# Two-layer attention and expert network: another order of the first loads and of the context keys

**Trace summary.** The page is one execution under the profiler, slowest core; times in us unless marked ns, Lnnn a source line. Parts: engine busy times, 40 slices in busy tenths (PEclk is TensorE's granted clock), DMA queues, the critical chain, the costliest instruction groups (busy, mean ns, idle before and its releaser), DMA issues. The chain is left out here.

```text
span 1401.2 us, 22564 instructions
## 1 busy us (share of the span) xinstructions
PE 1175.8 (84%) x6971; PEld 677.3 (48%) x6991; DVE 843.4 (60%) x2567; ACT 502.6 (36%) x1000; POOL 346.7 (25%) x540
## 2 busy tenths in 40 slices
PE   5269999999998599999999999477767459999993
PEld 4146666666664244444444444234434226666662
DVE  2266767676762577667667664467766635555554
ACT  2115555555555123323323322143333123333331
POOL 2323232423310000000000000334665633232321
PEclk9989999999999699999999999699888579999997
DMA  7976545444430998000000000011111111111115
GB/s 184 216 212 177 125 93 116 99 110 102 108 72 2 268 286 271 1 1 0 0 1 0 0 0 1 24 48 37 55 55 50 36 42 42 42 42 42 42 42 189
DMA packets 118160, 113.29 MB, mean 81 GB/s; under 512 B 14960, under 2 KB 109936, under 8 KB 115552
## 3 DMA queue, kind: packets, MB, share of 16 engines
q1 hardware_dynamic: 113728, 102.80, 29.2%
q0 software_dynamic: 4320, 9.12, 1.9%
HBM read 49.72 MB, written 54.69 MB: 75 GB/s over the span
## 5 line engine op out<-in xcount | busy, mean ns | idle before, releaser
L880 ACT ACTIVATE region<-bank 128x512 f32<-128x512 f32 x136 | 81.2, 597 | 237.6 <-PE bank L1648 237.5
L1224 DVE TENSOR_TENSOR region<-region,bank 128x512 f32<-128x512 f32 x136 | 93.5, 687 | 112.3 <-PE bank L1651 99.7
L846 ACT ACTIVATE region<-bank 128x512 f32<-128x512 f32 x256 | 139.1, 596 | 61.2 <-PE bank L1515 60.8
L1660 PE MATMUL bank<-region 128*128 128x512 f32 x272 | 140.6, 598 | 6.6 <-DVE region L1232 3.5
L1648 PE MATMUL bank<-region 128*128 128x512 f32 x272 | 140.9, 600 | 1.0 <-ACT region L871 0.8
L1651 PE MATMUL bank<-region 128*128 128x512 f32 x272 | 139.5, 594 | 0.0
L686 POOL TENSOR_SCALAR var_e<-mv 128x2 f32<-128x2 f32 (+1 forms) x40 | 8.9, 223 | 513.2 <-DVE mv L1009 513.2
L1054 DVE TENSOR_REDUCE nmax<-bank 128x2 f32<-128x512 f32 x128 | 88.1, 688 | 54.6 <-PE bank L1488 54.1
L776 POOL DMA_INDIRECT y_dram<-region,meta_i x71 | 68.0, 958 | 179.5 <-ACT region L967 176.1
L1417 DVE COPY region<-bank 128x512 f32<-128x512 f32 x71 | 49.1, 692 | 80.9 <-PE bank L1820 80.9
L1229 DVE TENSOR_TENSOR region<-region,bank 128x512 f32<-128x512 f32 x128 | 88.0, 688 | 13.0
(11 more groups left out here) (263 smaller groups left out, 2366.5 us busy)
## 6 DMA issues: line engine op xcount, KB each, us to landing
xs_dram<-yu SPq DMA_DIRECT2D x1, 17884.0 KB, 71.0
region<-own_q_scr SPq DMA_DIRECT2D x16, 768.0 KB, 5.9
region<-kc_scr SPq DMA_DIRECT2D x2, 3072.0 KB, 50.9
own_q_scr<-q_parts SPq DMA_DIRECT2D x32, 192.0 KB, 2.8
region<-own_k_scr SPq DMA_DIRECT2D x32, 192.0 KB, 5.6
region<-q_parts SPq DMA_DIRECT2D x96, 64.0 KB, 2.5
region<-xs_dram SPq DMA_DIRECT2D x71, 68.0 KB, 1.8
own_q_scr<-q_parts SPq DMA_DIRECT2D x32, 128.0 KB, 2.8
```

The lines of the kernel that those rows point to most:

```text
L846: act.activation(PR_OWN[u % 4][:, i, :], tr_ps[i][:, :], ACT.Exp, scale=SCALE).then_inc(O.probs[i], 1)
L880: act.activation(hid_s[:, slot, :], gate_ps[slot][:, :], ACT.Silu).then_inc(f.s_ready, 1)
L1224: dve.tensor_tensor(hid_t[:, slot, :], hid_s[:, slot, :], up_ps[slot][:, :], ALU.mult)\
L1660: pe.matmul(y_ps[:, :], w_down, hid_h[:, 1 - slot, :], start=(u == 1), stop=(u == units))\
```

**Starting point.**

| what | value |
|---|---|
| time, median of 3 | 1403.94 us |
| profiled execution, its own time | 1403.03 us |
| span of the profile | 1401.2 us |
| TensorE busy | 1175.8 us (84%) |
| VectorE busy | 843.4 us (60%) |
| ScalarE busy | 502.6 us (36%) |
| GpSimd busy | 346.7 us (25%) |
| mean granted TensorE clock | 0.938 of full speed |

**Reference program.**

```python
# x: (16, 256, 128) float32, ctx: (16, 64, 64) float32; 16 heads of 8
def attend0(h, ctx):                     # causal self attention + attention to the context
    q, k, v = heads(h @ Wq + bq), heads(h @ Wk + bk), heads(h @ Wv + bv)
    y = softmax(causal(q @ k.T * scale)) @ v
    qc = heads(h @ Wcq + bcq)
    kc, vc = heads(ctx @ Wck + bck), heads(ctx @ Wcv + bcv)
    y = y + softmax(qc @ kc.T * scale) @ vc
    return merge(y) @ Wp + bp
def attend1(h, ctx):                     # attention to the context alone
    q = heads(h @ Wq1.T)
    k, v = heads_kv(ctx @ Wkv1.T)
    return merge(softmax(q @ k.T * scale) @ v) @ Wo1.T
x = x + attend0(layernorm(x), ctx)
x = x + experts0(layernorm(x))           # 32 experts of 64, top 4 in groups, and a shared one
x = x + attend1(layernorm(x), ctx)
x = x + experts1(layernorm(x))           # 8 experts of 512, top 2
```

**Patch.** The loads that the first batch needs are issued first: on SyncE the context, its weights and the first batch's rows of `x` (a semaphore of their own), on ScalarE's queue four constants. The other constants and the rest of `x` follow, and what needs them waits for them later. The zeroing of two key buffers goes from GpSimd to VectorE. The first layer's context keys are cut, written and read back in two pieces: batches 0 to 3, written from ScalarE's queue, and batches 4 to 15, written by SyncE behind batch 0's stacks. The first layer's context values are made in slot (0, 0). The second layer's context keys and values are made ahead of the first feed-forward stage, around its first routing, and the keys are cut by GpSimd there.

```diff
@@ -71,8 +71,11 @@
 F_USES = 4 * NCH
-CONSTS = 16 * 18
+EARLY = 16 * 4
+CONSTS = 16 * 13
 SET_UP = 13
+KC_FLAT = 10
+KC_CUTS = [(0, 4), (4, B)]
...
         @block.sync
         def _(sp):
-            n = 0
-            for dst, name in ((identf[:, :], "c_identf"), (identb[:, :], "c_identb"), (keep[:, :], "c_keep"),
-                              (mask_nat[:, :, :], "c_mask_nat"), (mask_tr[:, :, :], "c_mask_tr"),
-                              (lower[:, :, :], "c_lower"), (sel0[:, :, :], "c_sel0"), (tri[:, :], "c_tri"), (ones[:, :], "c_ones"), (route_c[:, :], "c_route"),
-                              (bias_in[:, 0:6], "biases"), (w_att[0][:, :, :], "w_att0"),
-                              (w_att[1][:, :, :], "w_att1"), (w_ctx[:, :, :, :], "w_ctx"),
+            sp.dma_start(ctx_t[0:CC, :], t["ctx"]).then_inc(ctx_in, 16)
+            sp.dma_start(w_ctx[:, :, :, :], t["w_ctx"]).then_inc(ctx_in, 16)
+            sp.dma_start(X[:, 0:2, :], t["x"][:, 0:2, :]).then_inc(x0_in, 16)
+            for dst, name in ((identb[:, :], "c_identb"), (mask_nat[:, :, :], "c_mask_nat"), (mask_tr[:, :, :], "c_mask_tr")):
+                sp.dma_start(dst, t[name]).then_inc(consts_in, 16)
+            sp.dma_start(X[:, 2:NT, :], t["x"][:, 2:NT, :]).then_inc(x_in, 16)
+            for dst, name in ((lower[:, :, :], "c_lower"), (sel0[:, :, :], "c_sel0"), (tri[:, :], "c_tri"), (ones[:, :], "c_ones"),
+                              (route_c[:, :], "c_route"), (w_att[1][:, :, :], "w_att1"),
                               (w_router0[:, :], "w_router0"), (w_router1[:, :], "w_router1")):
                 sp.dma_start(dst, t[name]).then_inc(consts_in, 16)
             sp.dma_start(bp_row[:, :], t["bp"].partition_broadcast(P)).then_inc(consts_in, 16)
             sp.dma_start(router_bias[:, :], t["router_bias"].partition_broadcast(P)).then_inc(consts_in, 16)
-            sp.dma_start(ctx_t[0:CC, :], t["ctx"]).then_inc(ctx_in, 16)
-            sp.dma_start(X[:, :, :], t["x"]).then_inc(x_in, 16)
@@ -550,17 +558,11 @@
                 sp.wait_ge(O.kz_zeroed, k + 1)
                 key_tail(k).then_inc(O.kz_tails, 16)
-            def by_head(scr, s):
-
-                return scr.rearrange("(s r d) (j n) -> s (d j) r n", s=2, d=D, j=NJ)[s]
-
-            sp.wait_ge(kc_cut, 1)
-            for s in range(2):
-                rows = by_head(kc_scr[0], s)
-                for lo, hi, k in ((0, 3, 3), (3, 5, 2), (5, 6, 1)):
-                    sp.dma_start(rows[:, lo:hi, :], kc_parts[64 * s:64 * s + 64, 0:k, :]).then_inc(kc_written, 16)
-            sp.wait_ge(kc_written, 96)
-            sp.dma_start(KC[0:SROWS, :, :].rearrange("p j n -> p (j n)"), kc_scr[0]).then_inc(kc_in, 16)
+            def key_piece(i):
+
+                lo, hi = (2 * TC * x for x in KC_CUTS[i])
+                sp.wait_ge(kc_written, 96 * (i + 1))
+                sp.dma_start(KC[0:SROWS, :, lo:hi], kc_scr[0].rearrange("r (j n) -> r j n", j=NJ)[:, :, lo:hi]).then_inc(kc_in, 16)
             for s in range(OWN_FIRST, OWN_LAST + 1):
                 if alive(s):
@@ -587,6 +589,7 @@
                             sp.dma_start(rows[:, lo:hi, :], k_parts[64 * h:64 * h + 64, 0:k, :]).then_inc(O.k_written, 16)
                     if s == 0:
                         sp.wait_ge(O.kz_tails, 32)
+                        key_piece(0)
                     elif s == 2:
                         sp.wait_ge(O.last_zeroed, 1)
                         key_tail(2).then_inc(O.last_tail, 16)
@@ -600,12 +603,15 @@
                         sp.dma_start(KZ[s % 3][48 * h:48 * h + 48, :, h, :],
                                      own_k_scr[s % 2][48 * h:48 * h + 48, :].rearrange("p (j t) -> p j t", j=NJ))\
                           .then_inc(O.stack_in, 16)
-                if s == 1:
+                if s == 0:
                     sp.wait_ge(kc_cut, 2)
-                    rows = kc_scr[1].rearrange("(r q) (j n) -> (q j) r n", r=SLOTS, j=NJ)
-                    for lo, hi, k in ((0, 3, 3), (3, 5, 2), (5, 6, 1)):
-                        sp.dma_start(rows[:, lo:hi, :], kc_parts[:, 0:k, :]).then_inc(kc_written, 16)
+                    lo, hi = (2 * TC * x for x in KC_CUTS[1])
+                    for h in range(2):
+                        rows = by_head(kc_scr[0], h)
+                        for a, z, k in ((0, 3, 3), (3, 5, 2), (5, 6, 1)):
+                            sp.dma_start(rows[:, a:z, lo:hi], kc_parts[64 * h:64 * h + 64, 0:k, lo:hi]).then_inc(kc_written, 16)
+                    key_piece(1)
                 if s == 3:
                     sp.dma_start(w_gate0, t["w_gate0"]).then_inc(gu0_in, 16)
                     sp.dma_start(w_up0, t["w_up0"]).then_inc(gu0_in, 16)
@@ -616,8 +622,13 @@
             sp.wait_ge(S.yu_zeroed, 1)
             sp.dma_start(xs_dram.rearrange("(a p) c -> p a c", p=P),
                          yu[:, 0:ROW].unsqueeze(1).broadcast_to([P, E1 * NT + PADS, ROW])).then_inc(S.xs_filled, 16)
-            sp.wait_ge(kc_written, 144)
+            sp.wait_ge(kc_cut, 3)
+            rows = kc_scr[1].rearrange("(r q) (j n) -> (q j) r n", r=SLOTS, j=NJ)
+            for lo, hi, k in ((0, 3, 3), (3, 5, 2), (5, 6, 1)):
+                sp.dma_start(rows[:, lo:hi, :], kc_parts[:, 0:k, :]).then_inc(kc_written, 16)
+            sp.wait_ge(kc_written, 240)
             sp.dma_start(KC[0:SROWS, :, :].rearrange("p j n -> p (j n)"), kc_scr[1]).then_inc(kc_in, 16)
+            sp.wait_ge(vc_full, 8)
             sp.dma_start(w_gu_s, t["w_gu1"]).then_inc(w1_in, 16)
             sp.dma_start(w_dn_s, t["w_dn1"]).then_inc(w1_in, 16)
             sp.wait_ge(tails_in, 16)
@@ -665,8 +676,6 @@
                 done[0] += 1
                 pool.wait_ge(set_up, done[0])
-            for k in range(2):
-                pool.memset(KZ_F[k], 0.0).then_inc(O.kz_zeroed, 1)
             fill(neg_half[:, :], -0.5)
             for k in range(2):
                 fill(V[k][:, :, :, :], 0.0)
@@ -718,11 +726,13 @@
                     rsqrt(O, s + 1, 2)
                 if s == 0:
                     pool.wait_ge(kc_cut, 2)
+                    pool.wait_ge(consts_in, CONSTS)
+                    pool.wait_ge(x_in, 16)
                     pool.memset(KZ_F[2], 0.0).then_inc(O.last_zeroed, 1)
                 if alive(s - 1):
                     at_least(pool, O.pv_done, NJ * (s - 2))
-                    pool.wait_ge(vc_free, 8)
+                    pool.wait_ge(vc_free, 4)
                     spread_values(0, s - 1, (s - 1) % 2, O)
                 if alive(s - 3):
@@ -734,9 +744,19 @@
             pool.wait_ge(O.misc_free, len(OWN_ORDER))
             pool.memset(yu[:, :], 0.0).then_inc(S.yu_zeroed, 1)
             pool.wait_ge(S.yu_zeroed, 1)
-            with pool.Fori(0, NCH) as c:
+            rsqrt(F, 0, CT)
+            pool.wait_ge(kc_flat, KC_FLAT)
+            pool.tensor_copy(kc_parts[:, 0, :], kc_f).then_inc(kc_chain, 1)
+            pool.wait_ge(kc_chain, 7)
+            pool.tensor_tensor(kc_r, kc_f, kc_parts[:, 0, :], ALU.subtract).then_inc(kc_chain, 1)
+            pool.wait_ge(kc_chain, 8)
+            pool.tensor_copy(kc_parts[:, 1, :], kc_r).then_inc(kc_chain, 1)
+            pool.wait_ge(kc_chain, 9)
+            pool.tensor_tensor(kc_parts[:, 2, :], kc_r, kc_parts[:, 1, :], ALU.subtract).then_inc(kc_cut, 1)
+            with pool.Fori(1, NCH) as c:
                 rsqrt(F, c, CT)
+            pool.wait_ge(vc_free, 8)
             pool.wait_ge(F.misc_free, F_USES)
             for s in range(CTX_FIRST, CTX_LAST + 1):
                 if alive(s):
...
         @block.scalar
         def _(act):
-            act.wait_ge(consts_in, CONSTS)
+            for dst, name in ((identf[:, :], "c_identf"), (w_att[0][:, :, :], "w_att0"), (bias_in[:, 0:6], "biases"),
+                              (keep[:, :], "c_keep")):
+                act.dma_start(dst, t[name]).then_inc(early_in, 16)
+            act.wait_ge(early_in, EARLY)
             act.wait_ge(bias_done, 4)
-            for l in range(2):
-                act.wait_ge(kc_full, l + 1)
-                if l == 1:
-                    act.wait_ge(kc_cut, 1)
+            def flat_keys(l, h, lo, hi):
+
+                o = kc_f[:, 1024 * h:1024 * h + 1024].rearrange("p (b s t) -> p b s t", s=2, t=TC)
                 for s in range(2):
-                    for h in range(2):
-                        bias = bias_kz[:, 1, s:s + 1] if l == 0 else 0.0
-                        o = kc_f[:, 1024 * h:1024 * h + 1024].rearrange("p (b s t) -> p b s t", s=2, t=TC)
-                        act.activation(o[:, :, s, :], nat_ps[h][:, :].rearrange("p (b t) -> p b t", t=TC), ACT.Identity, bias=bias,
-                                       scale=keep[:, s:s + 1]).then_inc(kc_flat, 1)
+                    bias = bias_kz[:, 1, s:s + 1] if l == 0 else 0.0
+                    act.activation(o[:, lo:hi, s, :], nat_ps[h][:, :].rearrange("p (b t) -> p b t", t=TC)[:, lo:hi, :],
```

(104 more changed lines are left out.)

**Effect.** Run time went down by 0.53%.

| what | before | after |
|---|---|---|
| time, median of 20 runs | 1404.3 us (1401.3 to 1407.2) | 1397.3 us (1389.1 to 1406.9) |
| ratio, 95% interval | | 0.9947 [0.9929, 0.9965] |
| profiled execution, its own time | 1403.03 us | 1398.49 us |
| span of the profile | 1401.2 us | 1395.7 us |
| TensorE, VectorE, ScalarE, GpSimd busy | 1175.8, 843.4, 502.6, 346.7 us | 1193.7, 847.1, 502.7, 357.2 us |

What follows compares the result with a forecast made beforehand. The prediction took the kernel's start to be bound by a chain of loads and rearrangements, not by an engine. It summed 15 + 3 - 1 = 17 us off 1403.9 to 1387 us, range 1371 to 1398 us.

Steps and rivals of the forecast that it cites:

- an earlier start of batch 1: First attention stage: batch 1's scores come near 74 us instead of near 89 us, 15 us gained.
- key writes that leave the ramp: Ramp of the first attention stage: the second layer's 1.5 MB of key writes, which disturbed it, leave; about 3 us gained.
- the second layer's keys and values fit there, at a cost of about 1 us: Ahead of the first feed-forward stage: they fit while TensorE idles 5.04 us, then waits for routing; costs about 1 us.
- The worst case that the prediction named: Batch 1's stacks queue until 89 us, gaining nothing; added work delays the feed-forward stage 7 us: 1411 us; slower 0.05.
- the wait that was forecast: Between batches 0 and 1: 2.3 MB of context keys out and back stand in SyncE's order before batch 1's stacks.
- The first scores were put at 44 us: Kernel start, batch 0: first scores near 44 us instead of 72.32 us, some 28 us earlier, not all credited.

**Why the prediction was right in direction and too large in size.**

The prediction was a sum: 15 us from an earlier start of batch 1, 3 us from key writes that leave the ramp, less 1 us for the work put ahead of the feed-forward stage, 17 us in all. The measured 1397.3 us is just inside its range of 1371 to 1398 us, but the gain was 7 us, and 11 when it was measured again. In the first two traces, which are 5.5 us apart, about 11.5 us of the 17 are missing: 5.9 in the passage from the first attention stage to the first gate matmul of the feed-forward stage (6.9 lost, 1 forecast), 5.0 in the context attention stage, 0.9 in the last stage. The start gave 18.3 us for a forecast of 18, so near by luck: its two parts came as 17.3 and 1.0 us, not as 15 and 3.

**The main cause of the outcome.** The changed start brought the end of the first attention stage forward by 18.3 us (456.3 to 437.9 us), and the work put ahead of the feed-forward stage took 6.9 us of it back: the passage grew from 19.9 to 26.7 us. GpSimd's four instructions of 1.9 and 4.1 us, which cut the second layer's keys, lay on top of VectorE's routing of the first chunk, and three short VectorE instructions on the path were held until a GpSimd instruction ended: 0.23, 0.29 and 0.19 us became 3.38, 0.99 and 2.78. With this cut alone put off to the last chunk the three were back at 0.23, 0.29 and 0.19 us, the passage at 20.3 us, and the kernel took 1387.0 us (4 runs) instead of 1397.3 and, measured again, 1394.5.

**The step that failed: "the second layer's keys and values fit there, at a cost of about 1 us".** "There" is the passage, and the cost was 6.9 us. It was read from TensorE's idle time (5.04 us, then the wait for routing), and for TensorE it was right: with the cut put off, 11 us of key and value matmuls (3.78 and 7.09 us) cost 0.4 us, and TensorE still waited 3.10 us for the weights. But the moved work has a third part, 12 us of cutting on GpSimd, and VectorE's routing, which ends that wait, was not idle. The step asked where TensorE had room and not what the added GpSimd work would do to the engine that sets the end. The worst case that the prediction named held a delay of 7 us of this stage, put down to the added work; the delay came, and the other half of that case, batch 1's stacks waiting until 89 us, did not.

The Trainium skill, "SBUF — State Buffer", section "Who interferes with whom", says that VectorE and GpSimd share a pair of ports under an exclusive lock held for a whole instruction, that the first to come gets it and the other fully blocks; it names VectorE's copies, casts and `tensor_scalar` in their two-port modes, and instructions with two SBUF inputs against a GpSimd instruction that reads SBUF. The trace agrees: the `tensor_scalar` and the two `tensor_tensor` waited for the end of GpSimd's instruction within 0.2 us, and the reciprocal, with one input, kept its 0.95 us. No row shows the mode of the `tensor_scalar`. The order of arrival shows too: at the start of the kernel after, GpSimd's subtraction that takes 1.15 us when it is alone took 2.54 us, from 19.35 to 21.89 us, behind a VectorE subtraction that ended at 20.89 us.

```profile
18.84 2.05 DVE L1038 TENSOR_TENSOR region<-region 128x1536 bf16<-128x1536 f32 x1
19.35 2.54 POOL L702 TENSOR_TENSOR rest<-qf,q_parts 128x512 f32<-128x512 f32 x1
...
34.05 1.15 POOL L702 TENSOR_TENSOR rest<-qf,q_parts 128x512 f32<-128x512 f32 x1
```

**The start: right, with the wait that was forecast.** The first scores were put at 44 us and came at 42.26; batch 1's were put at 74 us and came at 71.81, against 72.32 and 89.08 before. That not all of the 30 us at batch 0 would last was the main judgement of the forecast, and it held: batch 1's stacks are written at 49.59 us, right behind the reload of the second key piece at 48.96 us, and TensorE waits 14.46 us for them. What the order of the loads and what the two pieces brought no run separates. Taking the second layer's work off the start brings nothing by itself: with this move alone the reload of the keys was still issued at 46.20 us (46.05 before) and the first scores still came at 72.30 us.

**The 3 us for the key writes that leave the ramp: not shown.** From batch 1's scores to the end of the first attention stage the kernel before took 367.2 us in both of its traces, and 363.3 to 366.1 us in the four with the changed start (the kernel after twice, with the cut put off, and with everything later). So 1 to 4 us were gained there, about the 3 us of the sum; but with the second layer's work alone moved these writes were gone as well, and the same stretch took 369.6 us. That the writes are the reason is not shown, and what else shortened it is open.

**What the prediction put at nothing: 5 us in the context attention stage** (from the first to the last load of the second layer's stacked queries). It took 176.2, 176.2 and 174.9 us in the three traces with the changed start, and 171.3, 170.0 and 172.7 us in the three without it, at granted clocks of 0.75 to 0.79 and 0.81 to 0.86 of full speed. The instructions of that stage did not change, and TensorE was busy 9 to 12 us longer with them in the two traces of the kernel after than in the first one before. With everything 18.5 us later the stage took 172.1 us in one trace at a clock of 0.83, but the kernel's 1412.7 us lay between the 1410 us expected if the clock goes with the time at which the stage runs, and the 1415 us expected if not. Over 20 runs of the changed kernel, time and mean clock go together (1389.1 us at 0.929, 1406.9 us at 0.908). They spread over 18 us where those of the kernel before spread over 6, but measured again it was 8 us over 10 runs against 12 over 13, so a wider spread of the changed kernel is not shown. Why the clock is lower in that stage is open.

**What to carry to other kernels.**

Work that is moved into an engine's idle time must be checked on every engine that it uses, and against the engine that ends the wait it is to fill: a long GpSimd instruction next to a chain of short VectorE instructions can hold some of them until it ends, here three of five, for 6.4 us. When a stage starts much earlier, follow the second batch and not the first: what was taken off the first batch's path stood on the second one's, and 17 of 30 us stayed.

**What the runs showed of the hardware that was not expected.**

A VectorE instruction of 0.19 us can show 2.78 us in the trace with no wait recorded in front of it, because GpSimd runs a 4.06 us instruction at that time; a reciprocal of 0.95 us and sixteen maxima of 1.19 us beside the same GpSimd work kept their lengths. TensorE's granted clock was at its lower level (0.50 of full speed, 1.2 of 2.4 GHz) for the first 18 and 24 us of the context attention stage (in steps of 6 us) in the two traces of the kernel before and for the first 30 us in both traces of the kernel after; it had fallen ahead of the stage, in or behind a stretch of 6 us in which TensorE was busy for 0.63 us. The same changed kernel took 1389.1 to 1406.9 us in 20 runs.
